# Graph attention stage: the sum of sender and receiver rows made by TensorE while it turns them

### What does this kernel compute?

```python
def mish(x):
    return x * jnp.tanh(jax.nn.softplus(x))
s_proj = jnp.einsum('nf,fhd->nhd', x, Ws) + bs
r_proj = jnp.einsum('nf,fhd->nhd', x, Wr) + br
se = s_proj[senders]
re = r_proj[receivers]
logits = jnp.einsum('ehd,d->eh', mish(se + re), aw) + ab[0]
lmax = jax.ops.segment_max(logits, receivers, num_segments=n)
ex = jnp.exp(logits - lmax[receivers])
denom = jax.ops.segment_sum(ex, receivers, num_segments=n)
alpha = ex / denom[receivers]
out = jax.ops.segment_sum(alpha[..., None] * se, receivers, num_segments=n)
...
x = _layernorm(x + _L2_gnn_ref(...), axis=-1)
```

### Which lines change?

TensorE now makes the sum: for each pair of edge columns it multiplies the gathered rows with the identity into PSUM (`zT`, turned, two buffers) and adds the receiver rows of the two columns to it. Mish is computed on the turned sums and written straight into `mT`, so the addition on VectorE, the turning of `mi` and ScalarE's copy out of PSUM are gone. TensorE works on window i's sums, then on window i - 1's logits. ScalarE computes a window's mish factors in one go, with `rows` ahead of it and `weights` at the end; on VectorE `maxima` comes after `residual`.

```diff
-                zz, sg, ww = (zsw[:, k, :, :] for k in range(3))
-                mi = sb("mi", [P, GW, D], F32, c1)
+                mi, sg, ww = (zsw[:, k, :, :].rearrange("p t d -> p (t d)") for k in range(3))
...
-                tp = ps("tp", [P, 1024], c1)
+                zT = ps("zT", [P, 2, 1024], c1)
...
-                        for g in range(NW):
+                        def turned_sums(g):
+                            pe.wait_ge(s_gr[g % NB], (g // NB + 1) * GW * 16)
+                            if g >= 3:
+                                pe.wait_ge(s_rl[g % 3], (g // 3) * 16)
+                            if g >= 2:
+                                pe.wait_ge(s_mish, g - 1)
+                            for q in range(HALVES):
+                                z = zT[:, g % 2, q * P:(q + 1) * P]
+                                nc.tensor.matmul(z, gx[:, g % NB, 2 * q:2 * q + 2, :].rearrange("p t d -> p (t d)"), ident[:, :], start=True, stop=False)
+                                for k in range(2):
+                                    last = nc.tensor.matmul(zT[k * D:(k + 1) * D, g % 2, q * P:(q + 1) * P], rr[:, g % 3, :, 2 * q + k], ident[:, :], start=False, stop=True)
+                            last.then_inc(s_z, 1)
+
+                        def logits(g):
                             pe.wait_ge(s_mish, g + 1)
-                            if g:
-                                pe.wait_ge(s_copied, g)
-                            for q in range(HALVES):
-                                last = nc.tensor.transpose(tp[:, q * P:(q + 1) * P], mi[:, 2 * q:2 * q + 2, :].rearrange("p t d -> p (t d)"), ident[:, :])
-                            last.then_inc(s_turned, 1)
-                            pe.wait_ge(s_copied, g + 1)
                             if g:
                                 pe.wait_ge(s_dm, g)
...
+                        pe.wait_ge(s_fill, NW + 1)
+                        for i in range(NW + 1):
+                            if i < NW:
+                                turned_sums(i)
+                            if i >= 1:
+                                logits(i - 1)
...
-                            A.activation(ww, zz, ACT.Relu, bias=c20[:, 0:1], scale=-1.0)
+                            A.activation(ww, zT[:, g % 2, 0:HALVES * P], ACT.Relu, bias=c20[:, 0:1], scale=-1.0)
...
-                        def turned(g):
-                            act.wait_ge(s_turned, g + 1)
-                            if g:
-                                act.wait_ge(s_logit, g)
-                            A.activation(mT[:, :], tp[:, 0:HALVES * P], ACT.Copy).then_inc(s_copied, 1)
...
                         for i in range(NW + 3):
+                            if i >= 3:
+                                deviation(i - 3, GW)
+                            if 0 <= i - 2 < NW:
+                                rows(i - 2)
                             if i < NW:
                                 mish_squares(i)
-                            if i >= 3:
-                                deviation(i - 3, GW)
-                            if 0 <= i - 1 < NW:
-                                turned(i - 1)
-                            if 0 <= i - 2 < NW:
-                                rows(i - 2)
-                            if 0 <= i - 1 < NW:
-                                weights(i - 1)
-                            if i < NW:
                                 mish_inverse(i)
                             if 0 <= i - 2 < NW:
                                 squares(i - 2, GW)
+                            if 0 <= i - 1 < NW:
+                                weights(i - 1)
...
-                        def messages_in(g):
-                            dve.wait_ge(s_gr[g % NB], (g // NB + 1) * GW * 16)
-                            if g >= 3:
-                                dve.wait_ge(s_rl[g % 3], (g // 3) * 16)
-                            V.tensor_tensor(zz, gx[:, g % NB, :, :], rr[:, g % 3, :, 0:GW].rearrange("p d t -> p t d"), ALU.add).then_inc(s_z, 1)
-
                         def mish(g):
                             dve.wait_ge(s_w, g + 1)
+                            V.scalar_tensor_tensor(mi, sg, 1.0, zT[:, g % 2, 0:HALVES * P], ALU.subtract, ALU.mult)
                             if g:
-                                dve.wait_ge(s_turned, g)
-                            V.scalar_tensor_tensor(mi[:, :, :], sg, 1.0, zz, ALU.subtract, ALU.mult)
-                            dve.drain()
-                            V.tensor_tensor(mi[:, :, :], mi[:, :, :], ww, ALU.mult).then_inc(s_mish, 1)
+                                dve.wait_ge(s_logit, g)
+                            dve.drain()
+                            V.tensor_tensor(mT[:, :], mi, ww, ALU.mult).then_inc(s_mish, 1)
...
                         for i in range(NW + 3):
                             if 0 <= i - 1 < NW:
                                 mish(i - 1)
-                            if i < NW:
-                                messages_in(i)
...
                             if 0 <= i - 2 < NW:
                                 sums(i - 2)
-                            if 0 <= i - 1 < NW:
-                                maxima(i - 1)
                             if 0 <= i - 2 < NW:
                                 dve.wait_ge(s_rows, i - 1)
                                 residual(heads(st[:, :, 0:C]), X[:, cols(i - 2), :], GW)
+                            if 0 <= i - 1 < NW:
+                                maxima(i - 1)
```

More of the change, by code:

```diff
@@ L1512, in gat_phase @@
             s_scat, s_aw, s_prep, s_fill, s_fin = sem("gat_scattered"), own("gat_aw"), own("gat_prep"), own("gat_fill"), own("gat_fill_in")
-            s_z, s_w, s_mish, s_turned, s_copied, s_logit = (own(f"gat_{k}") for k in ("z", "w", "mish", "turned", "copied", "logit"))
+            s_z, s_w, s_mish, s_logit = (own(f"gat_{k}") for k in ("z", "w", "mish", "logit"))
             s_nb, s_rows = own("gat_nbig"), own("gat_turned_sums")
```

### Where does the old version spend its time?

One profiled execution on the slowest core, in us unless ns is written; L12 is line 12 of the kernel. 1 busy time (PEld: TensorE's weight loads), 2 busy tenths in 40 slices (PEclk: granted clock), 3 DMA queues, 4 the chain that ended last, 5 costly groups with the idle time before them and its releaser, 6 DMA issues. The chain is left out here.

```text
span 5491.6 us, 51831 instructions
## 1 busy us (share of the span) xinstructions
PE 2697.3 (49%) x11690; PEld 1876.4 (34%) x11690; DVE 3516.0 (64%) x7665; ACT 2690.3 (49%) x7064; POOL 3731.4 (68%) x3545
## 2 busy tenths in 40 slices
PE   1888779997999512325888455502222122220000
PEld 1555445554666312323565354402221011110000
DVE  5999878885777535553333455467777677775544
ACT  2888644444666324444555455575444455551000
POOL 1777577774777267775776677588885676636776
PEclk9888889997998756655555555555555555555555
DMA  1444312222323474432333455464443344432222
GB/s 56 137 140 141 101 51 72 69 65 62 101 95 95 176 233 104 96 95 85 106 103 96 106 128 129 110 213 119 109 113 96 116 142 139 139 123 72 74 74 71
DMA packets 589044, 597.68 MB, mean 109 GB/s; under 512 B 397982, under 2 KB 478269, under 8 KB 581584
## 3 DMA queue, kind: packets, MB, share of 16 engines
q1 hardware_dynamic: 475616, 490.61, 28.1%
q0 software_dynamic: 113136, 103.92, 9.4%
HBM read 270.84 MB, written 323.46 MB: 108 GB/s over the span
## 5 line engine op out<-in xcount | busy, mean ns | idle before, releaser
L1619 POOL DMA_INDIRECT gx<-rows,meta x392 | 521.5, 1330 | 122.7 <-issue 119.3
L844 PE MATMUL pa<-hj,hp 128*128 128x392 f32 x1568 | 568.6, 517 | 37.5 <-DVE hj L1083 37.4
L2473 POOL DMA_INDIRECT gx<-rows,meta x392 | 414.0, 1056 | 201.2 <-issue 110.7
L831 POOL DMA_INDIRECT gv<-tab_m,meta x392 | 427.6, 1091 | 161.2 <-issue 119.2
L1339 POOL DMA_INDIRECT xo<-x_rows,meta x392 | 398.9, 1018 | 193.4 <-issue 119.2
L831 POOL DMA_INDIRECT gv<-tab_s,meta x392 | 415.1, 1059 | 119.7 <-issue 119.7
L530 POOL DMA_INDIRECT xg<-in_x_dram,meta x392 | 399.2, 1018 | 137.9 <-issue 109.5
L2691 POOL DMA_INDIRECT gx<-rows,idx x392 | 391.6, 999 | 136.5 <-issue 123.1
L2218 POOL DMA_INDIRECT gx<-rows,meta x392 | 381.2, 972 | 140.1 <-issue 119.2
L1991 POOL DMA_INDIRECT gx<-rows,meta x392 | 374.0, 954 | 131.9 <-issue 119.3
L2484 PE MATMUL bnp<-hq,meta 128*1 128x128 f32 x784 | 171.8, 411 | 499.3 <-ACT hq L2532 499.3
(11 more groups left out here) (544 smaller groups left out, 8506.9 us busy)
## 6 DMA issues: line engine op xcount, KB each, us to landing
sums<-acc SPq DMA_DIRECT2D x49, 1024.0 KB, 4.0
rows<-o SPq DMA_DIRECT2D x168, 224.0 KB, 2.1
srow<-srcT_d SPq DMA_DIRECT2D x56, 448.0 KB, 4.4
erow<-encT_d SPq DMA_DIRECT2D x56, 448.0 KB, 5.2
rows<-o SPq DMA_DIRECT2D x56, 448.0 KB, 3.6
lx<-rows SPq DMA_DIRECT2D x112, 224.0 KB, 2.9
gx<-rows,meta POOLq DMA_INDIRECT x1568, 2.8
sums<-acc SPq DMA_DIRECT2D x112, 224.0 KB, 2.4
```

The source lines that it names most:

```text
L831: pool.indirect_dma_start(out=gv[:, j:j + 1], out_offset=None, in_=tab_m if first else tab_s, in_offset=bass.IndirectOffsetOnAxis(ap=meta[ ...
L844: last = nc.tensor.matmul(pa[:, 0:T], hp[:, g % 2, t, :], hj[:, g % 2, t, :], start=False, stop=False)
L1619: pool.indirect_dma_start(out=gx[:, g % NB, t, :], out_offset=None, in_=T3s, in_offset=bass.IndirectOffsetOnAxis(ap=meta[:, j, SROW:SROW + ...
L2473: pool.indirect_dma_start(out=gx[:, c % NB, t, :], out_offset=None, in_=T4, in_offset=bass.IndirectOffsetOnAxis(ap=meta[:, c * GW + t, SRO ...
```

### What were the times without the change?

| | before |
|---|---|
| median of three runs | 5526.43 us (5515.55 to 5526.81) |
| profiled execution, its own time | 5493.74 us |
| span of the profile | 5491.6 us |
| first and last gather (L1619) of the stage | 3571.7 and 4211.5 us |
| GpSimd (POOL) busy | 3731.4 us, 68% |
| VectorE (DVE) busy | 3516.0 us, 64% |
| TensorE (PE) busy | 2697.3 us, 49% |
| ScalarE (ACT) busy | 2690.3 us, 49% |
| granted TensorE clock in the stage | 0.50 |

### What was predicted before the run?

The prediction took GpSimd's gathers to bound the stage; 0.3 to 0.8 us less per window over some 24 windows gave 7 to 20 us, likeliest 13 us, with start and tail about unchanged: 5513 us, range 5487 to 5541.

### Faster or slower?

The edit saved 1.0% of the run time.

The changed kernel takes 5465.32 us (median of four runs, 5458.93 to 5467.01) against 5522.07 us for the kernel before on the same chip: a ratio of 0.9897, 95% interval 0.9884 to 0.9910, 57 us less. The prediction had 5513 us.

A forecast was written before the change was run, and what follows sets the result against it.

The forecast's parts named there:

- The direction and the path: Attention stage: faster by over 0.2% at 0.50, through shorter gathers on GpSimd; likeliest 13 us less.
- The bound: Attention stage: GpSimd bounds it, 1.23 + 0.30 us a gather; work taken off VectorE or ScalarE is not on the path by itself.
- The mechanism: Gathers starting under a long VectorE instruction end about 0.8 us after it; stretching 3.4 to 4 us of a window.
- 0.3 to 0.8 us less per window, over some 24 windows 7 to 20 us: Stage's gathers: gain with L1792 off VectorE and mish's first operand from PSUM; likeliest 13 us.
- 42 passes for the sums in about 10 us, 3 us for the logits: TensorE per window: 21 FP32 multiplications of two passes each, about 10 us, 13 us with the logits, under 21.
- The named way to a slower kernel: TensorE: stride-15 loads not overlapping, 0.44 us a pass, 21.6 us per window, 5550 us; slower by over 0.2% 0.17.
- Start and tail: Stage's start and end: sum 10 us after the gather, not 1.7, yet both within about 3 us of before.

### Why was the prediction wrong?

The direction and the path were right, the size was not. The main cause of the 57 us is that the gathers of the attention stage, which GpSimd issues without a pause and which bound the stage, got shorter: 392 of them are busy 468.5 us instead of 521.5 us, since fewer of them start while VectorE runs an instruction with both inputs in SBUF.

**The bound.** The prediction said that GpSimd bounds the stage, at 1.23 + 0.30 us a gather, and that work taken from VectorE and ScalarE gains nothing by itself. That held before and after: in 410 us of mid-stage GpSimd idled for nothing but the 0.30 us between gathers. It is also shown by experiment. With an extra 1.7 us addition per window on VectorE, one version reading SBUF twice, its twin reading PSUM for one input, the kernels took 5511.7 and 5482.2 us (the kernel before took 5506.5 us beside them), at the same VectorE time. Both versions also held back SyncE's stores, which cost the PSUM one more, so the gathers show the difference better: busy 527.9 us in the one and 478.5 us in the other.

**The mechanism.** The prediction said that a gather that starts under a long VectorE instruction ends about 0.8 us after it. In all eight profiles (before, after and six experiments) every gather of the stage over 1 us started under a VectorE instruction and ended 0.69 to 0.86 us after it. But "long" was the wrong word: with one exception per profile (a copy of a 128x392 table from SBUF to SBUF at the start of the stage, which stretched one gather by 0.3 us) all those instructions have two inputs in SBUF. A reduction of 1.08 us, and mish's first instruction of 1.09 us with one input in PSUM, never stretched a gather; with mish's first instruction put back to reading SBUF for both, it did so 21 times of 24. The Trainium skill has this on the page "SBUF — State Buffer", section "Who interferes with whom": a VectorE instruction with two SBUF inputs contends with a GpSimd instruction that reads SBUF, and one with at most one SBUF input, outside the modes that use two ports, does not. The traces agree with it, for GpSimd instructions that issue gathers (mish's first instruction in the order of the kernel before: 27 of 27 gathers stretched with both inputs in SBUF, none of 26 with one in PSUM); whether the copy above ran in such a mode, no run here shows. The same section says of `tensor_tensor` that it was not seen to stall a DMA, and infers a reason; here the measurement decides: the addition, a `tensor_tensor`, stretched 27 gathers by 25.5 us.

**The size: the step that failed.** The term "0.3 to 0.8 us less per window, over some 24 windows 7 to 20 us" measured 1.7 to 1.8 us per window in mid-stage (14 gathers of 1.236 + 0.305 us against 14 of 1.107 + 0.305 us), and 45.9 us over the stage. It was read from one window, in which the addition cost 0.34 us and mish's first instruction 0.75 us, 1.1 us together; mish was given only part of that. Over the stage the addition had stretched 27 gathers by 25.5 us (0.9 us per window) and mish's first instruction 27 by 19.8 us (0.7 us per window). In the changed kernel both are gone, 45.3 us, and mish's second instruction took back 5.2 us; the rest of the 53.0 us that the gathers became shorter are 5.4 us under the scans that fill in the receiver rows at the start of the stage, about 3.4 us under messages and scan, and smaller ones. The prediction also took the holds as separate costs that can be subtracted, and it gave the new orders on ScalarE and VectorE no part in the length of the gathers. The runs showed neither to be so, and that subtracting the two over the whole stage (45.3 us) comes near the 45.9 us is partly luck:

| changed kernel with one part undone | stage, us more | gathers, busy us more | ratio to before |
|---|---|---|---|
| mish's first instruction reads SBUF | 18.5 | 19.0 | 0.9955 |
| old orders on ScalarE and VectorE | 30.8 | 23.4 | 0.9972 |
| an addition like the old one back on VectorE | 42.9 | 40.0 | 0.9986 |
| all (the kernel before) | 45.9 | 53.0 | 1 |

The three single losses add up to 92 us where the whole is 45.9 us. The gain needs all three parts at once: no addition, one mish instruction that does not hold, and the new orders, which leave a gap ahead of mish (which of the two orders does it was not tried). Where one is missing, mish's second instruction meets a gather in nearly every window (16 to 23 us in all, 5.2 us in the changed kernel) or its first does. The kernel before with VectorE's sum written to PSUM and nothing else changed gained 2.7 us in the stage and 9 us in time: mish's first instruction stretched no gather any more, its second 26 of 26 by 16.8 us.

**TensorE.** Predicted: 42 passes for the sums in about 10 us, 3 us for the logits. Measured: the sums of one window run from 3932.16 to 3941.68, 9.5 us or 0.23 us a pass at a granted clock of 0.50 (1.2 GHz), the logits 3.16 us. The named way to a slower kernel, a strided load that does not overlap with the multiplication at 0.44 us a pass, did not occur. First instruction of the sums and the logits behind them, from the changed kernel's timeline:

```profile
3932.16 0.80 PE L1638 MATMUL zT<-ident,gx 128*128 128x128 f32 x2 [6.89 <-DMA gx<-rows,meta]
...
3941.68 3.16 PE L1648 MATMUL lp<-aw,mT 128*128 128x8 f32 x14
```

**Start and tail.** Predicted within 3 us of before. From the stage's first gather, the gather of index 70 starts after 140.5 us (143.4 before), although GpSimd waited 9.0 us for the first messages, and the tail is 66.6 us (68.3 before). That the start came out so near is in part luck: the later sum did cost the 9.0 us, and 5.4 us of what made up for it are shorter holds under the fill-in scans, which the change does not touch. With the old orders put back the tail was 75.4 us, so the orders paid there too.

**What stays open.** The timed runs gained 57 us, the stage in the profiles 45.9 us. The profiled execution of the kernel before was itself quick, 5493.74 us against a median of 5522.07 us, while that of the changed kernel was at its median. Ahead of the stage the programs are the same, and yet its first gather came anywhere between 3571.7 and 3591.3 us in eight profiles of eight kernels, one profile each. Whether the missing 11 us are of that kind, or come from the layout of the code, was not tried. The split of the gain among the parts is that of these eight profiles: each locks into a repeating pattern of gather starts, and another pattern would give another split. The fill-in scans, the same in all eight, held gathers for 38 to 44 us, so a difference of some 5 us between two stages, such as the 2.7 us above, is not clear of chance.

### What carries over to other kernels?

Where GpSimd issues gathers back to back, list the VectorE instructions with two SBUF inputs and see how many gathers start under them over the whole stage, not in one window; an operand moved to PSUM or made by TensorE takes an instruction off that list at no cost in its own time. Then look which instruction follows the one you freed: the next gather start may fall on it, and a few short instructions or a little idle time in between can be worth more than the freed instruction. Expect such gains not to add up, and measure them together.

### What did the runs show of the hardware?

- Only a gather that starts under the VectorE instruction is held; one that started 0.11 us ahead of mish's second instruction (4048.36 and 4048.47 in the changed kernel) took 0.94 us, and that instruction its usual 1.09 us.
- Where both start nearly together, neither waits for long. In the kernel before, seven of the 34 gathers under the addition started within 0.04 us of it and took 0.94 to 0.95 us, and the addition 1.71 to 1.75 us instead of 1.67 to 1.70; those that started 0.05 to 0.09 us behind it were held in full, 2.41 to 2.46 us. At 0.04 us both occur.
- A held gather ends 0.69 to 0.72 us after the messages instruction, 0.74 to 0.77 us after a scan and 0.81 to 0.84 us after the other instructions of 896 elements; an undisturbed one takes 0.94 us. So a hold costs what is left of the VectorE instruction less 0.1 to 0.25 us.
- Loads and multiplications of FP32 passes with loads of 64 columns at a stride of 15 elements overlapped: seven groups of six passes in 9.5 us, 0.23 us a pass, as the logits with dense loads of 128 columns (3.16 us for 14).
